# Feed-forward weights summed and rounded one piece a unit, in units 8 to 31 and 34 to 58, in a fused attention and feed-forward kernel

### Which function is being tuned?

```python
def _weight_quant(w):
    scale = jnp.clip(jnp.mean(jnp.abs(w)), EPS)
    wq = jnp.clip(jnp.round(w / scale), -1.0, 1.0) * scale
    ...
# attention: 32 query heads, 8 key/value heads, head size 128; q and k are RMS-normalised
kv = jnp.concatenate([context, latents], axis=1)
q, k, v = latents @ Wq, kv @ Wk, kv @ Wv
scores = jnp.einsum('bhgqd,bhkd->bhgqk', qg, k) * scale
out = softmax(scores) @ v ; out @ Wo
# feed-forward, inner size 1376, activations rounded to int8 by row, weights to -1, 0, 1
gate = silu(bitlinear(x, w_gate)); up = bitlinear(x, w_up)
bitlinear(gate * up, w_down)
# the whole
x = x + attention(layernorm(x), ctx, ...)
x = x + feed_forward(layernorm(x), ...)
```

### What does the change do?

The sums of absolute values come in 24 pieces of 704 columns in units 8 to 31, where before they came in 48 of 352 in units 8 to 55. The scales are worked out in unit 33. The 24 pieces are scaled on ScalarE in units 34 to 57 and rounded and clipped on VectorE in units 35 to 58, one a unit. Sums and scaling stand at the end of ScalarE's unit; the clipping stands on VectorE between the low half of the values and the normalisation of the probabilities. Both use one pair of buffers, `f_raw`, and no longer the attention weights' buffer. TensorE waits for all rounded weights once, before the first gate and up product.

```diff
--- before.py
+++ after.py
@@ -30,17 +30,16 @@
 
 FPAD = 11 * 512
 GSTRIDE = FPAD // KC
-ABS_N = UNITS - 2 * TILES
-ABS_CH = 3 * FPAD // ABS_N
 TCH = 704
 TURNS = 3 * FPAD // TCH
-GU_TURNS = 2 * FPAD // TCH
 GUN = 344
 
 
 CTX_SETS = ((0, 1), (1, 2), (2, 4), (4, 6), (6, 8))
 CTX_UNITS = (2, 3)
-T_FIRST = UNITS - TILES + 1
+
+A_FIRST = TILES
+T_FIRST = A_FIRST + TURNS + 2
 LAST_PARTS = (range(0, 5), range(5, FFC))
 X_FIRST = UNITS - 4
 
@@ -70,10 +69,12 @@
 H_MAX, H_SCALE, H_INV, H_DEQ, H_MAX_A, H_MAX_B = (slice(i, i + 1) for i in (6, 7, 9, 10, 11, 12))
 
 
+def abs_in_unit(n):
+    return [n - A_FIRST] if 0 <= n - A_FIRST < TURNS else []
+
+
 def turns_of(n):
-
-    t = 3 * (n - T_FIRST)
-    return [u for u in (t, t + 1, t + 2) if 0 <= u < TURNS]
+    return [n - T_FIRST] if 0 <= n - T_FIRST < TURNS else []
 
 
 def stats_in(n):
@@ -135,7 +136,6 @@
 
         acc = sb("acc", [P, TILES * HID], F32)
         w_raw = sb("w_raw", [P, WG], F32)
-        t_raw = w_raw[:, 0:4 * TCH].rearrange("p (s c) -> p s c", s=4)
         ident = sb("ident", [P, P], F32)
         ident_bf = sb("ident_bf", [P, P], BF16)
         ones = sb("ones", [P, P], F32)
@@ -151,7 +151,7 @@
         ln_stat = sb("ln_stat", [P, 2, 6], F32)
         ln_mv = sb("ln_mv", [P, 2, 2], F32)
         ln_r = sb("ln_r", [P, 2, 4], F32)
-        asum = sb("asum", [P, ABS_N], F32)
+        asum = sb("asum", [P, TURNS], F32)
         fstat = sb("fstat", [P, 16], F32)
         fsum, wsc, winv = fstat[:, 0:3], fstat[:, 4:7], fstat[:, 8:11]
         xn = sb("xn", [P, 2, HID], F32)
@@ -163,7 +163,7 @@
         ws = sb("ws", [P, 2, 2, WG], F16)
         early = ExitStack()
         ctx_raw = sb("ctx_raw", [P, TILES, HID], F32, early)
-        abs_raw = sb("abs_raw", [P, 2, ABS_CH], F32, early)
+        f_raw = sb("f_raw", [P, 2, TCH], F32, early)
         w_junk = sb("w_junk", [P, 3, TCH], BF16, early)
         c_junk = sb("c_junk", [P, 2, HID], BF16, early)
         xs = sb("xs", [P, 2, 2, HID], F16, early)
@@ -252,7 +252,7 @@
         lat_in = sems("lat_in0 lat_in1")
         x_in, ctx_in = row_of_sems("x_in", TILES), row_of_sems("ctx_in", TILES)
         w0_in, w_in, abs_in = row_of_sems("w0_in", NP), row_of_sems("w_in", NP), row_of_sems("abs_in", 2)
-        tern_in = sems("tern_in0 tern_in1 tern_in2 tern_in3")
+        tern_in = sems("tern_in0 tern_in1")
         out_done = sems("out_done0 out_done1")
         norm_in, id_zero, id_done, id_bf_done, ones_done, half_done = sems(
             "norm_in id_zero id_done id_bf_done ones_done half_done")
@@ -357,7 +357,14 @@
 
             def load_abs(a):
                 need(sp, abs_done, a - 1)
-                sp.dma_start(abs_raw[:, a % 2, :], w_ffn[:, a * ABS_CH:(a + 1) * ABS_CH]).then_inc(abs_in[a % 2], 16)
+                sp.dma_start(f_raw[:, a % 2, :], w_ffn[:, a * TCH:(a + 1) * TCH]).then_inc(abs_in[a % 2], 16)
+
+            def load_tern(t):
+                if t < 2:
+                    sp.wait_ge(abs_done, TURNS)
+                else:
+                    sp.wait_ge(t_clipped, t - 1)
+                sp.dma_start(f_raw[:, t % 2, :], w_ffn[:, t * TCH:(t + 1) * TCH]).then_inc(tern_in[t % 2], 16)
 
             def turn_lat(t):
                 sp.wait_ge(lat_hi_done, t + 1)
@@ -404,19 +411,9 @@
                 load_w(0, i)
             turn_lat(1)
             load_x(3)
-            def load_tern(turns):
-                for t in turns:
-                    if t < 4:
-                        sp.wait_ge(w_lo_done, (GROUPS - 1) * NP + 5)
-                    else:
-                        sp.wait_ge(t_clipped, t - 3)
-                    sp.dma_start(t_raw[:, t % 4, :], w_ffn[:, t * TCH:(t + 1) * TCH]).then_inc(tern_in[t % 4], 16)
-
             for n in range(UNITS):
                 if n >= 3:
                     turn_p(n - 3)
-                if n == UNITS - TILES:
-                    load_tern(range(4))
                 if n >= 1:
                     turn_q(n - 1)
                     for g, i in splits_in(n - 1):
@@ -424,11 +421,11 @@
                             load_w(g + 1, i)
                     for i in {1: (1, 2), 2: (3, 4), 3: (6, 7)}.get(n, ()):
                         load_w(1, i)
-                if TILES <= n + 1 < TILES + ABS_N:
-                    load_abs(n + 1 - TILES)
-                if n >= T_FIRST:
-                    load_tern(range(max(4, 3 * (n - T_FIRST) + 3), 3 * (n - T_FIRST) + 6))
                 turn_k(n)
+                for a in abs_in_unit(n + 1):
+                    load_abs(a)
+                for t in turns_of(n + 1):
+                    load_tern(t)
                 if n < 4:
                     load_x(n + 4)
                 if n < 2:
@@ -442,7 +439,6 @@
             turn_q(UNITS - 1)
             turn_p(UNITS - 2)
             turn_p(UNITS - 1)
-            load_tern(range(3 * (UNITS - T_FIRST) + 3, TURNS))
 
             def store(t0, j):
                 sp.wait_ge(res_done, t0 + (j + 1))
@@ -608,19 +604,16 @@
                     act.wait_ge(lat_in[t % 2], 16 * (t // 2))
                 act.activation(xs[:, t % 2, 0, :], xn[:, t % 2, :], ACT.Copy).then_inc(lat_hi_done, 1)
 
-            def tern(turns):
-
-                for t in turns:
-                    act.wait_ge(tern_in[t % 4], 16 * (t // 4 + 1))
-                    if t == 0:
-                        act.wait_ge(wsc_done, 2)
-                    s = t * TCH // FPAD
-                    act.activation(t_raw[:, t % 4, :], t_raw[:, t % 4, :], ACT.Identity, scale=winv[:, s:s + 1],
-                                   bias=magic_col[:, :]).then_inc(t_scaled, 1)
+            def tern(t):
+                act.wait_ge(tern_in[t % 2], 16 * (t // 2 + 1))
+                act.wait_ge(wsc_done, 2)
+                m = t * TCH // FPAD
+                act.activation(f_raw[:, t % 2, :], f_raw[:, t % 2, :], ACT.Identity, scale=winv[:, m:m + 1],
+                               bias=magic_col[:, :]).then_inc(t_scaled, 1)
 
             def abs_sums(a):
                 act.wait_ge(abs_in[a % 2], 16 * (a // 2 + 1))
-                act.activation(abs_raw[:, a % 2, :], abs_raw[:, a % 2, :], ACT.Abs,
+                act.activation(f_raw[:, a % 2, :], f_raw[:, a % 2, :], ACT.Abs,
                                accum_out=asum[:, a:a + 1]).then_inc(abs_done, 1)
 
             def squares_k_high_v(n):
@@ -803,16 +796,15 @@
                     w_squares(g, i)
                 for g, i in splits_in(n):
                     split_w(g, i)
-                if n < TILES + ABS_N:
-                    abs_sums(n - TILES)
-                tern(turns_of(n)[0:2])
                 squares_k_high_v(n)
                 x_work(n)
                 exps(n - 2)
                 squares_q(n)
-                tern(turns_of(n)[2:3])
-
-            late = turns_of(UNITS)
+                for a in abs_in_unit(n):
+                    abs_sums(a)
+                for t in turns_of(n):
+                    tern(t)
+
             copy_xqt(0, 0)
             high_ot(UNITS - 4)
             exps(UNITS - 2)
@@ -825,9 +817,7 @@
             high_ot(UNITS - 2)
             silu(0, 0, 3)
             copy_xqt(1, 1)
-            tern(late[0:1])
             x_norm(2, 0)
-            tern(late[1:3])
             high_ot(UNITS - 1)
             ff_step(1, 1)
             with act.Fori(1, TILES // 2 - 1) as pair:
@@ -1078,7 +1068,7 @@
 
             def sums():
 
-                dve.wait_ge(abs_done, ABS_N)
+                dve.wait_ge(abs_done, TURNS)
                 dve.tensor_reduce(fsum, asum[:, :].rearrange("p (w c) -> p w c", w=3), AX.X, ALU.add).then_inc(fsum_done, 1)
 
             def scales():
@@ -1087,16 +1077,13 @@
                 dve.wait_ge(wsc_done, 1)
                 dve.reciprocal(winv, wsc).then_inc(wsc_done, 1)
 
-            def tern(turns):
-
-                for t in turns:
-                    dve.wait_ge(t_scaled, t + 1)
-                    dve.tensor_scalar(w_tern[:, t * TCH:(t + 1) * TCH], t_raw[:, t % 4, :], MAGIC, 1.0,
-                                      ALU.subtract, ALU.min).then_inc(t_clipped, 1)
-                for t in turns:
-                    dve.wait_ge(t_clipped, t + 1)
-                    dve.tensor_scalar(w_tern[:, t * TCH:(t + 1) * TCH], w_tern[:, t * TCH:(t + 1) * TCH], -1.0, None,
-                                      ALU.max).then_inc(t_done, 1)
+            def tern(t):
+                dve.wait_ge(t_scaled, t + 1)
+                dve.tensor_scalar(w_tern[:, t * TCH:(t + 1) * TCH], f_raw[:, t % 2, :], MAGIC, 1.0,
+                                  ALU.subtract, ALU.min).then_inc(t_clipped, 1)
+                dve.wait_ge(t_clipped, t + 1)
+                dve.tensor_scalar(w_tern[:, t * TCH:(t + 1) * TCH], w_tern[:, t * TCH:(t + 1) * TCH], -1.0, None,
+                                  ALU.max).then_inc(t_done, 1)
 
 
             def x_stats(t, i):
@@ -1289,16 +1276,15 @@
                 norm_q(n - 1)
                 for g, i in splits_in(n):
                     split_w(g, i)
```

(19 more changed lines are left out.)

### What did one profiled run look like?

One profiled execution on the slowest core, in us unless ns is written; L12 is line 12 of the kernel. 1 busy time (PEld: TensorE's weight loads), 2 busy tenths in 40 slices (PEclk: granted clock), 3 DMA queues, 4 the chain that ended last, 5 costly groups with the idle time before them and its releaser, 6 DMA issues.

```text
span 717.9 us, 15200 instructions
## 1 busy us (share of the span) xinstructions
PE 679.0 (95%) x4836; PEld 439.5 (61%) x4843; DVE 586.9 (82%) x1352; ACT 506.0 (70%) x1916; POOL 396.9 (55%) x528
## 2 busy tenths in 40 slices
PE   7788899999999999999999999999999998698996
PEld 6555566666666666666666666666666665454663
DVE  5789898699768976897689868987897889977985
ACT  5686568666866776677767776687566766776884
POOL 1667666566656665666656665765575557420200
PEclk8998999999999999999999999999999999989999
DMA  8596477657764676568555765686547676630011
GB/s 270 129 221 130 75 160 155 113 94 148 160 122 80 163 153 117 91 144 172 114 94 116 182 127 82 117 181 133 88 93 148 158 158 158 176 51 6 29 45 45
DMA packets 203742, 89.73 MB, mean 125 GB/s; under 512 B 183056, under 2 KB 189328, under 8 KB 203664
## 3 DMA queue, kind: packets, MB, share of 16 engines
q1 hardware_dynamic: 203664, 88.78, 59.4%
HBM read 42.60 MB, written 2.10 MB: 62 GB/s over the span
## 4 chain that ended last, share of the span: by engine, by line
PE 70%; DVE 13%; ACT 6%; POOL 4%; issue 3%; DMA 2%; SPq 1%; DVEq 0%; POOLq 0%; ACTq 0%
PE b_o L1362 6%; PE b_o L1363 6%; PE b_o L1364 6%; PE b_q L1362 6%; PE b_q L1363 6%; PE b_kv L1362 6%; PE b_kv L1363 6%; PE b_kv L1364 6%; PE b_q L1364 6%; ACT prob L649 3%; PE b_o L1541 2%; PE b_up L1508 2%; PE b_s L1364 2%; PE b_s L1363 2%; PE b_ot L1364 2%
## 5 line engine op out<-in xcount | busy, mean ns | idle before, releaser
L649 ACT ACTIVATE prob<-b_s,s_neg,wstat 128x128 f32<-128x128 f32 x256 | 113.9, 456 | 74.1 <-DVE s_neg L963 74.0
L1362 PE MATMUL b_kv<-ws,kvt 128*128 128x256 f16 x512 | 141.6, 277 | 2.1 <-DMA kvt<-xs 1.3
L1363 PE MATMUL b_kv<-ws,kvt 128*128 128x256 f16 x512 | 141.6, 277 | 0.0
L1364 PE MATMUL b_kv<-ws,kvt 128*128 128x256 f16 x512 | 141.6, 276 | 0.0
L533 POOL TENSOR_TENSOR qs<-qn,qs 128x512 f16<-128x512 f32 x64 | 90.6, 1415 | 67.9 <-DVE qs L957 67.8
L1362 PE MATMUL b_q<-ws,kvt 128*128 128x512 f16 x256 | 98.5, 385 | 11.8 <-DVE qn L952 10.7
L1362 PE MATMUL b_o<-ws,ot 128*128 128x512 f16 x256 | 98.0, 383 | 5.0 <-DVE ot L988 5.0
L1363 PE MATMUL b_q<-ws,kvt 128*128 128x512 f16 x256 | 98.5, 385 | 0.0
L1364 PE MATMUL b_q<-ws,kvt 128*128 128x512 f16 x256 | 98.2, 384 | 0.0
L1363 PE MATMUL b_o<-ws,ot 128*128 128x512 f16 x256 | 98.0, 383 | 0.0
L1364 PE MATMUL b_o<-ws,ot 128*128 128x512 f16 x256 | 97.9, 382 | 0.0
(11 more groups left out here) (173 smaller groups left out, 1748.2 us busy)
## 6 DMA issues: line engine op xcount, KB each, us to landing
w_raw<-w_attn SPq DMA_DIRECT2D x32, 336.0 KB, 3.6
abs_raw<-w_ffn SPq DMA_DIRECT2D x48, 176.0 KB, 3.3
w_raw<-w_ffn SPq DMA_DIRECT2D x24, 352.0 KB, 3.8
w_raw<-w_attn SPq DMA_DIRECT2D x16, 352.0 KB, 3.6
w_raw<-w_attn SPq DMA_DIRECT2D x16, 256.0 KB, 3.2
acc<-x SPq DMA_DIRECT2D x8, 256.0 KB, 3.7
ctx_raw<-ctx_t SPq DMA_DIRECT2D x8, 256.0 KB, 4.3
qt<-qs SPq DMA_TRANSPOSE x128, 2.8
```

What stands on the lines that cost most here:

```text
L649: e = act.activation(prob[:, i, :], b_s[:, i * P:(i + 1) * P], ACT.Exp, bias=s_neg[:, i:i + 1], scale=s_scale, accum_out=p_sum[:, i:i + 1])
L1362: pe.matmul(dst, hi, rhi, start=first, stop=False)
L1363: pe.matmul(dst, hi, rlo, start=False, stop=False)
L1364: return pe.matmul(dst, lo, rhi, start=False, stop=last)
```

### How fast was the old version?

| what | value |
|---|---|
| median of 3 runs | 719.26 us (719.25 to 720.38) |
| profiled execution: its own time | 719.69 us |
| profiled execution: span | 717.9 us |
| TensorE matmul busy | 679.0 us (95%) |
| VectorE busy | 586.9 us (82%) |
| ScalarE busy | 506.0 us (70%) |
| GpSimd busy | 396.9 us (55%) |
| DMA engines, mean busy share | 59.4% |
| chain of work that ended last | PE 70%, DVE 13%, ACT 6%, POOL 4% |

### What was expected?

TensorE was taken to bound the kernel until about 560 us, VectorE the last eight attention units. Gains of 5.2, 2, 1.4 and 1 us, about 9.6, less some 1.8 gave about 7.8 us less: 711.4 us, range 707.5 to 716.0.

### Did it help?

Faster: a run takes 1.4% less time than it did.

| what | before | after |
|---|---|---|
| median, runs side by side on one chip | 719.5 us (719.25 to 720.38, 4 runs) | 709.56 us (708.95 to 710.2, 4 runs) |
| ratio | | 0.9862, 95% interval 0.9847 to 0.9878 |
| profiled execution's own time | 719.69 us | 709.61 us |
| its span | 717.9 us | 707.8 us |
| TensorE matmul busy | 679.0 us | 673.0 us |

What follows compares the result with a forecast made beforehand.

Steps and rivals of the forecast that it cites:

- TensorE as the limit until 560 us and VectorE after it: TensorE busy without a gap until about 560 us, 9.10 us a unit; VectorE takes over in the last eight units.
- The gain of units 57 to 63: Last attention units: VectorE's unit falls from about 11.3 to under 9.1 us; TensorE's qn waits, 5.2 us, should go.
- The cost of the middle: Units splitting two weight pieces, three groups: VectorE's 9.3 us overruns 9.10, qn comes late; 0.6 us a group, some 1.8 us.
- The gap before the third-last output product: TensorE's 4.0 us wait for ot there: 2 us counted as saved, as other steps still lie between two matmul groups.
- The clock: After the ot wait TensorE ran at granted clock 0.50; about 2.4 us estimated lost, 1.4 counted back.
- The last three pieces: Three pieces in the first feed-forward steps: taking them out gives perhaps 1 us.
- The way to the other side: Split units' lag lasts through ScalarE's exponentials; TensorE loses 0.5 us in each of 24 units, about 722 us; slower: 0.06.
- The sums in units 8 to 31: Sums of absolute values there run on ScalarE alone, in its idle time, and cost nothing.

### Why was the prediction right in sum and wrong in two of its terms?

The forecast was 711.4 us, 7.8 us less; measured were 709.56 us, 9.9 us less. The main cause is the one named: rounding three pieces a unit on VectorE made it, and not TensorE, the limit of units 57 to 63. With only that rounding cut to 8 columns in the kernel before, it took 710.94 us beside 720.0; with only ScalarE's scaling cut, 719.67 us; with only the sums moved, 719.21 us. That the total came within 2.1 us of the forecast is in part luck, as two errors of opposite sign stand in it. Point by point:

- TensorE as the limit until 560 us and VectorE after it: this held, but for a wait of TensorE of 1.2 us near 554 us. In the changed kernel VectorE is busy 16.2 instead of 18.6 us at 600 to 620 us, and the waits of TensorE for the normalised queries in the last units shrink from 5.2 to 0.9 us.
- The gain of units 57 to 63 was too small in the sum: 5.2 us were counted for the waits for normalised queries, and 7.6 us came. Three things were missing. The wait of 1.2 us for a transposed q belongs to the change too, since its loads are no longer four at once ahead of the transposes; with only their order turned in the kernel before, TensorE gained 1.3 us. Two waits of 0.3 us each for the low half of the values, at 601 and 612 us, went as well. And a wait as listed is shorter than the delay. In the changed kernel, matmuls of the scores are issued every 0.055 us but show 0.22 us each, so a delay of 0.40 us shows as 0.24:

```profile
389.08 0.22 PE L1346 MATMUL b_s<-kt,qt 128*128 128x128 f16 x1
389.13 0.22 PE L1347 MATMUL b_s<-kt,qt 128*128 128x128 f16 x1
389.59 0.39 PE L1345 MATMUL b_q<-ws,kvt 128*128 128x512 f16 x1 [0.24 <-DVE qn L942]
```

- The cost of the middle was mis-sized by half: 1.8 us were allowed, 3.5 us were paid. The place was right (the units that split weight pieces, in three groups, through late normalised queries). The number that was off is VectorE's time for a piece: 1.04 us there (0.695 + 0.344) and not 0.85. In the kernel before, VectorE was busy 8.47 of the 9.10 us of such a unit, so the unit comes to 9.51 us and not 9.3, and overruns TensorE's by 0.4 us and not 0.2. The changed kernel's trace agrees: VectorE runs without a gap there, and one unit takes 9.54 us (379.31 to 388.86 to 398.40, the starts of qn) against TensorE's 9.12:

```profile
379.31 0.68 DVE L942 TENSOR_TENSOR qn<-b_q,q_r 128x512 f32<-128x512 f32 x1
...
388.86 0.68 DVE L942 TENSOR_TENSOR qn<-b_q,q_r 128x512 f32<-128x512 f32 x1
...
398.40 0.68 DVE L942 TENSOR_TENSOR qn<-b_q,q_r 128x512 f32<-128x512 f32 x1
```

A second limit lies just below it. With the rounding cut to 8 columns in the changed kernel the unit still takes 9.52 us (378.01 to 387.52), now with VectorE waiting 0.35 us for ScalarE, whose scaling of a piece stands between the squares and the high half of ot. The forecast named that scaling but gave it no part in the loss of these units. What is then left of the loss, 1.7 us, was not taken apart by a run without the scaling; the order of the trace points at it.
- The gap before the third-last output product: halving from 4.0 to 2.0 us was forecast, and 2.3 us were left. Maximum, negation and low half of ot do lie between the two matmul groups, as said; the high half of ot did not count, as it was done 1.1 us before VectorE came to the low half. What shrank is VectorE's backlog: the maximum starts 2.4 us after the last score product before and 0.7 us after it in the changed kernel.
- The clock: at 628 to 632 us of the kernel before, behind the gap, the granted clock was 0.50, which is 1.2 GHz; in the changed kernel it is 1.00, 2.4 GHz, at 619 to 631 us. The loss was put at 2.4 us and only 1.4 counted, as it was open whether the shorter gap would keep the clock. It did: the lead grows by 2.4 us there. The kernel before with its gap filled with 16 idle matmuls, and nothing else, took 717.68 us beside 720.0, 2.3 us less. The Trainium skill, "TensorE: Matmul & The Clock Gate", "What's actually happening", says that the slow state is the default and activity lifts it; the trace of the filled gap agrees, with a granted clock of 1.00.
- The last three pieces, which stood in the first feed-forward steps, were to give 1 us: 1.4 us came there.
- The way to the other side, a lag that lasts and costs each of 24 units 0.5 us, did not happen. TensorE loses time at the query products of units 37 to 40, 45 to 48 and 53 to 56, and 0.14 us at unit 34; in the units between, which split one piece or none, it loses nothing more.
- The sums in units 8 to 31 cost nothing, as forecast: TensorE's place against the kernel before stays at -0.09 us from unit 7 to 33.

In sum, gains were undercounted by about 4 us (13.6 came, 9.6 were counted) and the cost by 1.7, and the two errors partly cancelled.

### What carries over to other kernels?

Work that must be done once, and whose inputs are there early, belongs in the units where the limiting engine is another one; here 24 pieces of rounding moved from 8 units to 24 gave 1.4% with no work saved. To price what such a piece costs in a steady unit, take the unit with the most other work and the piece's time at the place where it will stand: 1.04 us here, not the 0.85 of the medians elsewhere. Then look for the next limit too, a loop that leads from an instruction round through the engines to itself a unit later: here it took 9.52 us, beside 9.54 of VectorE's own work and 9.12 of TensorE's. Take gains and losses from the times of the same matmul in both traces, since listed waits leave out the first tenths of a microsecond, and look behind each long gap of TensorE for the granted clock.

### What did the runs show of the hardware that was not expected?

- VectorE's two instructions for a piece took different times, and the longer ones lie beside GpSimd's. The first step rounds and clips at 1, the second clips at -1. In the kernel before, the second step of a batch's first piece took 1.18 us where the median is 0.33 (VectorE first, then GpSimd):

```profile
605.74 0.52 DVE L1094 TENSOR_SCALAR w_tern<-w_raw 128x704 bf16<-128x704 f32 x1
606.29 1.18 DVE L1098 TENSOR_SCALAR w_tern<-w_tern 128x704 bf16<-128x704 bf16 x1
```

```profile
605.90 1.37 POOL L533 TENSOR_TENSOR qs<-qn,qs 128x512 f16<-128x512 f32 x1 [1.11 <-DVE qs L957]
```

It starts inside GpSimd's 1.37 us instruction and ends at 607.47 us, 0.2 us after that. So a batch of three pieces cost VectorE about 3.0 us in the last units (605.74 to 608.77) and not 2.5. In the changed kernel the first step takes 0.695 us in all 24 units, where 0.516 was the median before, and in each of them it starts 0.3 us before GpSimd ends the low half of k:

```profile
375.79 0.69 DVE L1082 TENSOR_SCALAR w_tern<-f_raw 128x704 bf16<-128x704 f32 x1
```

```profile
375.44 0.67 POOL L524 TENSOR_TENSOR ks<-kn,ks 128x256 f16<-128x256 f32 x1 [1.11 <-DVE ks L966]
```

Cut to 8 columns, the same first step took 0.340 us at this place and 0.164 in the last units. So the 0.18 us that it costs more doesn't depend on its columns: with 8 columns it ends 0.03 us after GpSimd's instruction, as if its work began only then. No run moved one of the two apart from the other. The Trainium skill, "SBUF — State Buffer", "SBUF: two separate sides", says of the port pair that VectorE and GpSimd share that it is an exclusive lock, not a bandwidth split, and that the loser fully blocks; the trace agrees in the 1.18 us instruction.
- The clock fell at the gap of 4.0 us before the third-last output product in all four kernels with that gap and nothing in it, and not at the gap of 3.1 us (VectorE's late rounding cut to 8 columns in the kernel before) or of 2.3 us (the changed kernel). In the run with only the sums moved it fell later than in the kernel before (1.00 at 624 to 628 us, 0.61 at 628 to 632 us) behind the same 4.03 us gap. From that output product to the one behind the fourth gate and up product that kernel took 14.6 us, the kernel before 15.4 and the one with the gap filled 12.9, so the price of such a gap varies from run to run, here 1.7 and 2.4 us.
- The length of a gap alone doesn't say whether the clock falls. With VectorE's late rounding cut to 8 columns, the clock kept 1.00 at the 3.1 us gap and fell to 0.50 at 700.9 to 702.9 us, behind waits of TensorE of 1.1 and 0.5 us, which the changed kernel has at the same place at 1.00. That cost 1.7 us.
